# Down products three units behind the up products instead of two

## The edit

The constant LAG goes from 2 to 3. It sets three things: behind which unit the down products come (in the first L2 and in every pass), how many units of the first L2 are left to `first_l2_ends`, and the slot `AT_L2_END` at which VectorE and ScalarE take up the finished L2 of the next batch.

```diff
 W0_LOADS = ((0, 1), (1, 3), (3, 5), (5, 7), (7, 8))
-LAG = 2
+LAG = 3
 HID = 4
 ...
 AT_L2_END = STREAM.index(("layer2", U2 - 1)) + LAG + 1
```

## The program it belongs to

```python
def reference(x, cond_8, ...):
    # L0: x + x @ (sum_g cond[g] * (weight[g] * mask)) + bias
    w_bot = einsum('bg,got->bot', cond_8, weight * mask);  x = x + einsum('bnt,bot->bno', x, w_bot) + bias
    # L1: base product plus rank-16 adapters of 8 experts, weighted by cond
    x = x + (x @ W_base.T + b_base + 2.0 * lora(x, As, Bs, cond_8))
    # L2: one expert of 8 per batch, by argmax of cond_8
    up, gate = x @ wu.T + bu, x @ wg.T + bg              # 256 -> 512
    x = x + ((silu(up) * gate) @ wd.T + bd)              # 512 -> 256
    # L3: shared MLP plus the top 2 of 8 experts, weighted by a softmax; 256 -> 1024 -> 256
    y = sum_e w_e * ((gelu(x @ gate_e) * (x @ up_e)) @ down_e) + (gelu(x @ gate_s) * (x @ up_s)) @ down_s
    return x + y
```

## Baseline

| what | value |
|---|---|
| median of 3 runs | 499.15 us (498.92 to 500.74) |
| the profiled execution's own time | 500.33 us |
| its span in the profile | 498.0 us |
| TensorE busy | 492.1 us, 99% |
| VectorE busy | 354.0 us, 71% |
| ScalarE busy | 175.3 us, 35% |
| granted TensorE clock, mean | 0.995 |

### One profiled run, no edit

One profiled execution on the slowest core, in us unless ns is written; L12 is line 12 of the kernel. 1 busy time (PEld: TensorE's weight loads), 2 busy tenths in 40 slices (PEclk: granted clock), 3 DMA queues, 4 the chain that ended last, 5 costly groups with the idle time before them and its releaser, 6 DMA issues.

```text
span 498.0 us, 6449 instructions
## 1 busy us (share of the span) xinstructions
PE 492.1 (99%) x2176; PEld 405.6 (81%) x2176; DVE 354.0 (71%) x570; ACT 175.3 (35%) x273; POOL 2.1 (0%) x8
## 2 busy tenths in 40 slices
PE   8999999999999999999999999999999999999997
PEld 6778887888888888888888888888888888888885
DVE  4788998568676878675768678765866764666664
ACT  6745232325342333234443323332434122333330
POOL 0010000000000000000000000000000000000000
PEclk9899999999999999999999999999999999999999
DMA  8823422221313102311323110313222200130001
GB/s 285 369 70 122 133 80 84 100 92 63 128 63 105 43 0 68 122 63 64 126 70 120 42 42 12 114 63 126 63 80 109 79 28 0 64 123 4 0 1 42
DMA packets 10097, 41.94 MB, mean 84 GB/s; under 512 B 1888, under 2 KB 1888, under 8 KB 10080
## 3 DMA queue, kind: packets, MB, share of 16 engines
q1 hardware_dynamic: 8208, 37.79, 21.3%
q10 hardware_dynamic: 1872, 3.94, 2.2%
HBM read 39.62 MB, written 2.10 MB: 84 GB/s over the span
## 4 chain that ended last, share of the span: by engine, by line
PE 94%; DVE 3%; DMA 1%; issue 1%; SPq 0%; ACT 0%; DVEq 0%
PE act_ps L209 9%; PE lin_ps L209 9%; PE act_ps L207 9%; PE lin_ps L207 9%; PE act_ps L208 9%; PE lin_ps L208 9%; PE out_ps L209 8%; PE out_ps L208 8%; PE out_ps L207 8%; DMA const_sb<-consts_dram 1%; PE aux_ps L207 1%; PE aux_ps L209 1%; PE aux_ps L208 1%; PE aux_ps L352 1%; PE aux_ps L361 1%; PE aux_ps L363 1%
## 5 line engine op out<-in xcount | busy, mean ns | idle before, releaser
L437 ACT ACTIVATE act_out<-act_ps 128x512 f32<-128x512 f32 x96 | 57.4, 598 | 254.7 <-PE act_ps L209 247.3
L501 DVE SCALAR_TENSOR_TENSOR hid_f<-act_out,cur_mix,lin_ps 128x512 f32<-128x512 f32 x64 | 47.9, 748 | 73.1 <-PE lin_ps L209 73.1
L514 DVE TENSOR_TENSOR hid_l<-hid_f,hid_h 128x512 fp32r<-128x512 f32 x112 | 77.6, 693 | 3.9
L412 DVE TENSOR_TENSOR ring_l<-raw,ring_h 128x768 fp32r<-128x768 f32 x80 | 76.1, 952 | 0.1
L406 ACT ACTIVATE ring_h<-raw 128x768 fp32r<-128x768 f32 x80 | 66.9, 839 | 0.0
L512 DVE CAST hid_h<-hid_f 128x512 fp32r<-128x512 f32 x112 | 47.9, 427 | 5.0 <-DVE hid_f L498 0.7
L207 PE MATMUL act_ps<-x_h,ring_h 128*128 128x512 f32 x128 | 50.7, 396 | 0.0
L209 PE MATMUL act_ps<-x_l,ring_h 128*128 128x512 f32 x128 | 49.9, 390 | 0.0
L207 PE MATMUL lin_ps<-x_h,ring_h 128*128 128x512 f32 x128 | 49.9, 390 | 0.0
L209 PE MATMUL out_ps<-hid_l,ring_h 128*128 128x512 f32 x128 | 49.8, 389 | 0.0
L209 PE MATMUL lin_ps<-x_l,ring_h 128*128 128x512 f32 x128 | 49.8, 389 | 0.0
(11 more groups left out here) (180 smaller groups left out, 807.1 us busy)
## 6 DMA issues: line engine op xcount, KB each, us to landing
raw<-w_dram SPq DMA_DIRECT2D x44, 768.0 KB, 4.3
out_dram<-out_sb ACTq DMA_DIRECT2D x8, 256.0 KB, 2.0
w_raw<-w_dram SPq DMA_DIRECT2D x3, 512.0 KB, 6.7
x_f<-x_dram ACTq DMA_DIRECT2D x3, 512.0 KB, 3.9
w_raw<-w_dram SPq DMA_DIRECT2D x2, 256.0 KB, 5.7
const_sb<-consts_dram SPq DMA_DIRECT2D x2, 256.0 KB, 7.4
x_f<-x_dram SPq DMA_DIRECT2D x1, 512.0 KB, 8.3
out_sb<-consts_dram ACTq DMA_DIRECT2D x1, 256.0 KB, 2.8
```

The source lines that it names most:

```text
L412: eng.tensor_tensor(l, src, h.bitcast(F32), ALU.subtract).then_inc(weight_split, 1)
L437: nc.scalar.activation(act_out[:, par, :], act_ps[par][:, :], ACT.Gelu_apprx_tanh).then_inc(act_done, 1)
L501: ins = nc.vector.scalar_tensor_tensor(out=hid_f[:, par, :], in0=act_out[:, par, :], scalar=cur_mix[:, e:e + 1], in1=lin_ps[par][:, :], op ...
L514: nc.vector.tensor_tensor(hid_l[:, buf, :], hid_f[:, par, :], hid_h[:, buf, :].bitcast(F32), ALU.subtract).then_inc(hid_split, 1)
```

## Timing with the edit

Run time went up by 1.6%.

| what | before | after |
|---|---|---|
| median, first measurement | 499.21 us (498.92 to 500.74, 4 runs) | 507.66 us (506.09 to 509.35, 4 runs) |
| ratio, 95% interval | | 1.0162 (1.0132 to 1.0192) |
| median, second measurement on one chip | 498.43 us (497.86 to 500.26, 13 runs) | 505.33 us (504.80 to 509.36, 4 runs) |
| ratio, 95% interval | | 1.0167 (1.0125 to 1.0210) |
| profiled execution, its time and span | 500.33 and 498.0 us | 506.09 and 503.8 us |

The change makes the kernel slower, by 8.4 us at the first measurement and by 6.9 us at the second.

The account below looks back on a forecast made before the run. TensorE was taken to bound the kernel, busy 492.1 of 498.0 us. A base of 499.15 plus 2.0 us lost (0.65 + 1.36) gave 501.1 us, range 499.6 to 502.4.

Parts of the forecast that it names:

- every pass asks for weights and products 1.36 us earlier: Every pass, from its fourth unit: moving each first down product (6 matmuls) behind one more unit advances requests by 1.36 us.
- one more down product follows at the end: End of a pass: one more down product simply follows there, and the change removes no matmul.
- The first L2 stalls about 1.15 us for the low weights of unit 3: First L2: unit 3's up products would be reached at 28.69, its low weights done at 29.79; stage ends about 0.8 us later.
- the old wait for hidden values: First L2: the wait for unit 3's hidden values, 0.22 us beyond the normal spacing, goes.
- In the first pass TensorE meets VectorE's masked sum: First pass, slot 10's transposes: reached at about 77.3 with one down product fewer behind it, 0.65 + 1.36, about 2.0 us lost.
- In the steady state VectorE and ScalarE have slack for that: Steady state of the passes: both engines can absorb requests for weights and products coming 1.36 us earlier.
- only two places, both before 77 us: First L2 and first pass: only there is VectorE late, so only they can change the time.
- later passes lose nothing: Passes after the first: no splits of shared weights on VectorE, so no loss.

## Afterwards

### Why the prediction was wrong

The forecast was 501.1 us, a loss of 2.0; measured were losses of 8.4 and 6.9 us. The main cause of the measured outcome is a wait that it did not see: in each of three passes, TensorE waits for a store on ScalarE (the copy of the next batch's transposed L0 matrix out of PSUM, which the products that merge L0 and L1 read) that is queued behind a split of weights, and that split now waits for a later down product. It makes 4.6 of the 6.6 us by which the traces differ, counted from the first product of the first L2. The stages named here are stretches between fixed landmarks of the trace. With the store alone put ahead of the split, the changed kernel took 500.82 us (1.7 above before); with the late split alone in the kernel before, 503.44 us (4.3 above); with both in the kernel before, 498.43 us, equal to before.

Point by point:

- *From the fourth unit on, every pass asks for weights and products 1.36 us earlier, and one more down product follows at the end.* Right: the stage from the last batch's apply products (the product of its x with the merged matrix) to the last output additions is 152.51 us against 151.15, 1.36 more.
- *The first L2 stalls about 1.15 us for the low weights of unit 3, loses the old wait for hidden values, and ends 0.8 us later.* Right in mechanism: TensorE stands from 27.91 to 29.06, 1.15 us, the old wait is gone, and the first L2 is 0.90 us longer. The forecast's own terms give 1.15 - 0.22 = 0.93 us; it wrote 0.8, then 0.7, then 0.65, and no row shows why. With the distance of three in the first L2 alone that stage is 0.86 us longer; the time, 0.34 us above before, is too uncertain to confirm it.
- *In the first pass TensorE meets VectorE's masked sum (the sum that the transposes of the next L0 matrix read) about 0.65 us later than before and with one down product, 1.36 us, fewer done.* Right: counted from the first product of the first L2 it meets it at 56.89 us instead of 56.22, 0.67 later, and the 1.36 us appear at the end. The close match owes something to luck, as the step from 0.8 to 0.65 had no source. With the store put ahead of the split, so that only these parts are left, the traces show 2.06 us and the timing 1.7, where the forecast had 2.0.
- *"In the steady state VectorE and ScalarE have slack for that", so that only two places, both before 77 us, can change the time, and later passes lose nothing.* This is the step that failed. The slack was judged by whether a unit's own weights and hidden values come in time. They do: ScalarE's split waits in 56 places of the trace, for 114.1 us in all, and in the passes TensorE waits for low weights only once, 0.8 us in the first pass. But the same queue carries other work for TensorE. In slot 11 of a pass (a slot is the step in which TensorE does one unit's up products) it is the store of the transposed L0 matrix, needed at the start of slot 12, directly behind the down product that frees the split. From the recorded end of that down product (85.43) it is 0.10 us to the start of the split, 0.75 us from there to the start of the store, and 0.41 us until its first half is there and the merged products start at 86.69: 1.26 us of wait in the profile. By starts alone the merged products come 1.65 us behind the last down product instead of 0.24, 1.41 us later, and take 1.65 us instead of 1.54 until the next product starts. Together that is the 1.52 us by which each of the three passes grew.

The trace and the code of the kernel before held enough to see it: the split starts at 83.34, ahead of the down products that start from 84.01 to 85.14, the store is done by 84.73, before the last of them starts, and `split_high` waits on `down_done`. What the forecast left out was to lay that wait, with its new number, into ScalarE's program order and to ask what stands behind it.

The Trainium skill, "Perfetto Trace Analysis", section "Per-engine timelines", says that the queues of ScalarE and VectorE are strictly first in, first out. By that rule the trace agrees: the store, whose input TensorE had transposed by 77.22 (76.56 + 0.66), starts at 86.28, behind the split that started at 85.53, and with only the order of the two changed it starts at 82.65 while the split waits until 84.94. The same section says that a matmul's recorded end is computed and not observed. In this trace a matmul is recorded with 0.39 us while the next one starts after 0.23 us, so the lengths of stages given here go by starts.

The 1.8 us between the first measurement (8.4) and the traces (6.6) are not part of the mechanism as far as runs show. A second measurement gave 6.9, and single executions with a granted clock of 0.992 to 0.997 took about 1 to 4 us longer, of the kernel before as well (500.26 us at 0.997 and 502.61 us at 0.993, against medians of 498.43 and 499.13). In the first measurement of the change three of four executions had such a clock, and the one at full clock took 506.09 us. In the second it was one of four, and of the kernel before 9 of 38. Whether the change makes a low clock more frequent is not shown. Where in the execution the clock was low is shown only in some traces, below.

### What to carry to other kernels

When a transfer or a product is moved later, follow the semaphore it raises to every engine that waits on it, and then down that engine's program order: the instruction that waits may have slack while the one behind it has none. A wait of an engine that is mostly idle (ScalarE was busy 36% of the span) is free only if nothing urgent is queued behind it. Where such a wait can't be avoided, put the work that the bottleneck needs ahead of it; here that alone gave back 4.5 of 6.6 us in the traces.

### What the runs showed of the hardware

The scatter of single executions comes at least in part from the first 20 us. In the profiled execution of the kernel with a distance of two, the late split and the store ahead, the windows are (busy time of PE, PEld, DVE, ACT, POOL, then granted clock, DMA share and GB/s):

```profile
10.00:15.00 5.00, 4.93 (x20) 4.52 (x21) 3.64 (x6) 2.08 (x3) 0.00 (x0) 0.62 1.03 410
15.00:20.00 5.00, 4.64 (x20) 3.73 (x19) 2.38 (x5) 2.28 (x5) 0.00 (x0) 0.70 1.02 425
20.00:25.00 5.00, 5.00 (x22) 3.87 (x21) 4.80 (x9) 4.43 (x7) 0.00 (x0) 1.00 0.47 166
```

and in the changed kernel's they are

```profile
10.00:15.00 5.00, 4.40 (x29) 3.69 (x29) 4.11 (x8) 3.36 (x6) 0.00 (x0) 1.00 1.05 423
15.00:20.00 5.00, 5.00 (x22) 3.95 (x23) 4.40 (x10) 3.57 (x7) 0.00 (x0) 1.00 1.01 423
```

A granted clock of 0.62 and 0.70 is a mean of the stretch, between the two levels of 1.2 and 2.4 GHz. TensorE had stood idle for 2.0 us, waiting for constants, until 10.06, and had small products behind that. The first product of the first L2 started at 22.47 us instead of 19.67, and that execution took 502.27 us against a median of 498.43. In the profiled execution of the kernel before the clock was low as well, 0.50 (the level of 1.2 GHz) from 12.5 to 15 us, behind a wait of 1.1 us for the same constants, and the first product started at 20.46. The changed kernel's trace has a wait of 1.0 us there and full clock. What sets the two apart is not shown. In the execution of 502.27 us none of the stages behind the first product changed (17.45, 38.80, 27.66, 238.70 and 151.15 us). So for differences of a few microseconds the stages counted from the first product are steadier than the span: they repeated within 0.04 us wherever two traces share the code of a stage.
